# A graph network on one core: a pair's marks in one bf16 comparison, all count stores on one queue, and a rebuilt stretch behind the last chunk

### What does this kernel compute?

```python
q = (node_attr @ Wq).reshape(n, H, DQ // H)                    # n 3125, H 8, DQ 64
x_src = node_attr[src]
k = _conv_per_edge(x_src, edge_attr, edge_sh, ...)             # (x_src * g @ Wlin) * rad
v = _conv_per_edge(x_src, edge_attr, edge_sh, ...)
alpha = jnp.einsum('ehq,qk,ehk->eh', q[dst], Wdot, k)
amax = jax.ops.segment_max(alpha, dst, num_segments=n)
ealpha = jnp.exp(alpha - amax[dst])
denom = jax.ops.segment_sum(ealpha, dst, num_segments=n)
out = segment_sum((ealpha / denom[dst])[..., None] * v, dst) @ Wout
x = _layernorm(x + out)
for i in range(3):
    h = x + jax.ops.segment_sum(x[src], dst, num_segments=n)
    ...                                                        # two matrices, relu, batch norm
```

### Which lines change?

- Marks: a pair's four pair marks become one comparison of two bf16 tensors, 125 x 1000, whose innermost four elements are the pair's two steps and two halves; the four place marks that VectorE makes for every second pair become one of 125 x 500. TensorE reads the marks with a step of four elements.
- Stores: those of the second pair leave ScalarE's queue for SyncE's, and four buffers take the place of two for the narrowed counts.
- Behind the last chunk: the query blocks of 23 steps and the rows of most are loaded ahead; ScalarE alone copies the turned scores (four banks) and the weights (three banks), where it took turns with VectorE; the forward scan goes in five pieces, each behind its copies; the subtraction goes in six pieces for four; GpSimd clears the sums; the first eight loads of values wait only for the subtraction.

```diff
-    PIECES = [(0, 4), (4, 7), (7, 10), (10, 13)]
+    RELAID = [(0, 4), (4, 7), (7, 10), (10, 13)]
+    SCANNED = [(0, 4), (4, 7), (7, 10), (10, 12), (12, 13)]
+    PIECES = [(0, 1), (1, 4), (4, 7), (7, 10), (10, 12), (12, 13)]
...
-        iota_pair = sb("iota_pair", [128, PW], F16)
+        place_no = sb("place_no", [128, P, 2 * JA], BF16)
+        pair_no = sb("pair_no", [128, PW, 2 * JA], BF16)
...
-        ohp = bufR[0:P, 500:1500].bitcast(BF16).rearrange("p (k t j c) -> p k t j c", k=2, t=2, j=JA)
+        ohp = bufR[0:P, 500:1500].bitcast(BF16).rearrange("p (k c t j) -> p k c t j", k=2, t=2, j=JA)
+        ohl_0 = bufR[0:P, 0:250].bitcast(BF16).rearrange("p (c t j) -> p c t j", t=2, j=JA)
...
+            def numbers(of, m, n):
+                return of[:, bass.ds(2 * m, 2), :].rearrange("p t j -> p (t j)").unsqueeze(1).to_broadcast([P, n, 2 * JA])
 
             def mark(m, k):
                 dve.wait_ge(s_counted, m + 1)
-                for t in range(2):
-                    for j in range(JA):
-                        if k == 0:
-                            dve.tensor_scalar(ohl[:, k, t, j, :], iota_p[0:P, :], loA[:, bass.ds(2 * m + t, 1), j], None, ALU.is_equal)
-                        oh_pair = dve.tensor_scalar(ohp[:, k, t, j, :], iota_pair[0:P, :], pairA[:, bass.ds(2 * m + t, 1), j], None, ALU.is_equal)
-                oh_pair.then_inc(s_marked, 1)
+                if k == 0:
+                    dve.tensor_tensor(ohl_0.rearrange("p c t j -> p c (t j)"), place_no[0:P, :, :], numbers(lo_bf, m, P), ALU.is_equal)
+                dve.tensor_tensor(ohp[:, k, :, :, :].rearrange("p c t j -> p c (t j)"), pair_no[0:P, :, :], numbers(pair_bf, m, PW),
+                                  ALU.is_equal).then_inc(s_marked, 1)
...
-                        mm = pe.matmul(bank[4][0:P, t * PW:(t + 1) * PW], lhsT=ohl[:, k, t, j, :], rhs=ohp[:, k, t, j, :],
+                        mm = pe.matmul(bank[4][0:P, t * PW:(t + 1) * PW], lhsT=ohl[:, k, t, j, :] if k else ohl_0[:, :, t, j], rhs=ohp[:, k, :, t, j],
                                        start=(j == 0), stop=(j == JA - 1))
...
@@ ScalarE @@
-                for m, k, seen in pairs:
-                    if k == 1:
-                        puts(m, k)
...
@@ SyncE: stores @@
-                for m, k, seen in pairs:
-                    if k == 0:
-                        puts(m, k)
+                if pairs:
+                    puts(pairs)
...
@@ SyncE: blocks and rows ahead @@
+            def tail_blocks(some):
+                for s in some:
+                    b = sp.value_load(walkB[0:1, 1, s:s + 1], min_val=0, max_val=NB - 1)
+                    sp.dma_start(q_tail[:, s - NC - 1, :], q_table[bass.ds(b, 1)][0]).then_inc(s_q_tail, 16)
...
+            for n, (s, m, home, at) in enumerate(DL_TAIL):
+                sp.dma_start(dl_tail[home][:, at:at + m, :].rearrange("p s e -> p (s e)"),
+                             rows_in_line[s * GE:(s + m) * GE].partition_broadcast(128)).then_inc(s_dl_tail[n], 16)
...
@@ VectorE: steps behind the last chunk @@
-            with dve.Fori(IT, SB // 2 - 1) as i:
-                for q in range(2):
-                    one_hot(i + q, 1 - q, 2 * i + q + 1)
-                    alpha(2 * i + q, 2 * NC, bank[1 - q])
+            for s in range(NC, SB):
+                if s + 1 < SB:
+                    tail_one_hot(s + 1)
+                scores(s, c[s % 4], 2 * NC, bank[1 - s % 2])
+                c_now = c[s % 4]
+                if s % 4 == 3 and s + 1 < SB:
+                    c = chunks_of(s + 1)
+                add_scores(s, c_now)
...
-            for k in range(0, CG, 2):
-                dve.wait_ge(s_alT, k + 1)
-                dve.tensor_copy(al[:, k * GE:(k + 1) * GE].rearrange("c (p j) -> c j p", j=G),
-                                bank[0][:, 0:GE].rearrange("c (j p) -> c j p", j=G)).then_inc(s_alc, 1)
...
-            link(dve.tensor_tensor_scan(run, pen[:, 0:CE], al, BIG, ALU.add, ALU.max))
+            for a, b in SCANNED:
+                e = slice(a * GE, b * GE)
+                dve.wait_ge(s_ala, b)
+                link(dve.tensor_tensor_scan(run[:, e], pen[:, e], al[:, e], run[:, a * GE - 1:a * GE] if a else BIG, ALU.add, ALU.max))
...
@@ ScalarE: copies of the turned scores; the weights alike @@
-            for k in range(1, CG, 2):
+            for k in range(CG):
                 act.wait_ge(s_alT, k + 1)
                 act.copy(al[:, k * GE:(k + 1) * GE].rearrange("c (p j) -> c j p", j=G),
-                         bank[1][:, 0:GE].rearrange("c (j p) -> c j p", j=G)).then_inc(s_ala, 1)
+                         bank[4 + k % 4][:, 0:GE].rearrange("c (j p) -> c j p", j=G)).then_inc(s_ala, 1)
...
@@ GpSimd @@
+            pool.wait_ge(s_sub, len(PIECES))
+            pool.memset(acc, 0.0).then_inc(s_acc0, 1)
+            pool.wait_ge(s_eTa, CG)
```

More of the change, by code:

```diff
@@ L136, in gnn @@
         keep = mark_mem[0:P, 0:SA]
-        loA, pairA = (mark_mem[0:P, c:c + JA * SA].rearrange("p (s j) -> p s j", j=JA) for c in (SA, SA + JA * SA))
+        loA = mark_mem[0:P, SA:SA + JA * SA].rearrange("p (s j) -> p s j", j=JA)
+        lo_bf, pair_bf = (mark_mem[0:P, c:c + JA * SA // 2].bitcast(BF16).rearrange("p (s j) -> p s j", j=JA)
+                          for c in (SA + JA * SA, SA + JA * SA * 3 // 2))
         dstB = sb("dstB", [P, SB, G])
@@ L194, in gnn @@
         cnt = bufR[0:P, 2500:3500].rearrange("p (k t c) -> p k t c", k=2, t=2)
-        cnt_bf_rows = bufR[:, 3500:4000].bitcast(BF16).rearrange("p (k t c) -> p k t c", k=2, t=2)
-        cnt_bf = cnt_bf_rows[0:P]
+        cnt_bf_rows = [a.rearrange("p (t c) -> p t c", t=2) for a in (bufR[:, 3500:3750].bitcast(BF16), bufR[:, 3750:4000].bitcast(BF16),
+                                                                      bufP[:, 4900:5400], bufP[:, 5400:5900])]
+        cnt_bf = [rows[0:P] for rows in cnt_bf_rows]
         cnt_res_rows = bufR[:, 4000:4500].bitcast(BF16).rearrange("p (k t c) -> p k t c", k=2, t=2)
@@ L250, in gnn @@
         s_idx_x, s_idx0, s_idx = sem("s_idx_x"), sem("s_idx0"), sem("s_idx")
+        s_q_tail = sem("s_q_tail")
+        s_dl_tail = [sem(f"s_dl_tail{n}") for n in range(3)]
         s_dl_rows, s_dl_st, s_ohT, s_q_edges, s_reduced, s_half = (sem(n) for n in ("s_dl_rows", "s_dl_st", "s_ohT", "s_q_edges", "s_reduced", "s_half"))
@@ L259, in gnn @@
         s_cnt0, s_away, s_placed, s_marked, s_counted, s_taken, s_narrowed, s_dropped = (sem(n) for n in ("s_cnt0", "s_away", "s_placed", "s_marked", "s_counted", "s_taken", "s_narrowed", "s_dropped"))
[L260 removed]
+        s_adj_st = [sem(f"s_adj_st{r}") for r in range(4)]
+        s_adj_res_st = [sem(f"s_adj_res_st{k}") for k in range(2)]
         s_afree = sem("s_afree")
         s_dpair0, s_dpair, s_pen_rows, s_pen_st, s_pen, s_not_first, s_not_last = (sem(n) for n in ("s_dpair0", "s_dpair", "s_pen_rows", "s_pen_st", "s_pen", "s_not_first", "s_not_last"))
[L264 removed]
+        s_relaid, s_alT, s_ala = (sem(n) for n in ("s_relaid", "s_alT", "s_ala"))
         s_endsd, s_endT, s_carT, s_rowE = (sem(n) for n in ("s_endsd", "s_endT", "s_carT", "s_rowE"))
[L266 removed]
+        s_sub, s_exp, s_eT, s_eTa = (sem(n) for n in ("s_sub", "s_exp", "s_eT", "s_eTa"))
+        s_acc0 = sem("s_acc0")
         s_values_ld = [sem(f"s_values_ld{u}") for u in range(NV)]
@@ L293, in within, with two_pairs, slot_ago, slot_on @@
             return not isinstance(g, int) or g < NC
-        def two_pairs(g):
-            return [(2 * g, 0, g), (2 * g + 1, 1, g)]
+        def two_pairs(i, q):
+            g = 2 * i + q
+            return [(2 * g, 0, g, 2 * q, i), (2 * g + 1, 1, g, 2 * q + 1, i)]
         def one_pair(i, q):
-            return [(2 * i + q + TWO, q, i + TWO // 2)]
+            return [(2 * i + q + TWO, q, i + TWO // 2, q, i)]
+        def slot_ago(i, q):
+            return (i, 0) if q else (i - 1, 1)
+        def slot_on(i, q):
+            return (i + 1, 0) if q else (i, 1)
         def by_row(a):
@@ L385, in _, with windows_of, put, puts @@
             over_sp = {}
-            def windows_of(m):
-                return nc.values_load_multi_w_load_instructions(goal[0:1, bass.ds(2 * m, 2)], engines=[mybir.EngineType.SP],
+            def windows_of(m, n):
+                return nc.values_load_multi_w_load_instructions(goal[0:1, bass.ds(2 * m, n)], engines=[mybir.EngineType.SP],
                                                                 min_val=0, max_val=NWA + DUMMY - 1)[1]
[L391 to L400, removed]
-                for t in range(2):
-                    put(w[t], k, t)
-                with sp.If(over_sp["reg"]):
-                    sp.wait_ge(s_dropped, m + 1)
+            def put(w, t, table, rows, landed):
+                sp.dma_start(table[:, bass.ds(w, 1), :].rearrange("p o c -> p (o c)"), rows[:, t, :]).then_inc(landed, 16)
+            def puts(pairs):
+                w = windows_of(pairs[0][0], 2 * len(pairs))
```

(141 more changed lines are left out.)

95 lines of the change are left out of this document (43 added, 52 removed).

### Where does the old version spend its time?

One profiled execution on the slowest core, in us unless ns is written; L12 is line 12 of the kernel. 1 busy time (PEld: TensorE's weight loads), 2 busy tenths in 40 slices (PEclk: granted clock), 3 DMA queues, 4 the chain that ended last, 5 costly groups with the idle time before them and its releaser, 6 DMA issues.

```text
span 2632.8 us, 73674 instructions
## 1 busy us (share of the span) xinstructions
PE 2101.1 (80%) x15819; PEld 1686.7 (64%) x15819; DVE 1930.3 (73%) x5711; ACT 1343.1 (51%) x2995; POOL 1445.5 (55%) x1458
## 2 busy tenths in 40 slices
PE   3258888888888888888888888854499997989895
PEld 2147777777777777777777777753377774444443
DVE  4769999999999999999998777756777775020204
ACT  1048888888888888888887666610100002010101
POOL 4347777777777777777777777700188880000000
PEclk9579999999999999999999999965699998999897
DMA  3445455555555555555555444434277773434331
GB/s 70 53 95 137 129 134 132 131 135 130 131 128 134 128 132 134 130 137 131 131 130 131 116 113 116 114 89 67 75 223 224 224 202 147 159 147 159 142 153 38
DMA packets 395386, 344.09 MB, mean 131 GB/s; under 512 B 284796, under 2 KB 325184, under 8 KB 392639
## 3 DMA queue, kind: packets, MB, share of 16 engines
q1 hardware_dynamic: 252175, 233.47, 32.9%
q0 software_dynamic: 69056, 54.09, 9.1%
q10 hardware_dynamic: 74096, 55.77, 7.4%
HBM read 236.91 MB, written 105.21 MB: 130 GB/s over the span
## 4 chain that ended last, share of the span: by engine, by line
DVE 31%; PE 30%; issue 19%; DVEq 13%; DMA 3%; POOL 2%; ACT 1%; SPq 1%; ACTq 0%; POOLq 0%
PE bank L1087 12%; PE bank L970 7%; DVE bufR L1355 6%; DVE bufR L1367 4%; DVE bufR L1354 3%; DVEq L1530 3%; DVE qk L1332 3%; PE bank L958 3%; PE bank L960 2%; DVE bufP L1527 2%; DVEq L1355 2%; DVE bufA L1312 1%; DVE bufR L1362 1%; DVEq L1354 1%; POOL bufA L562 1%
## 5 line engine op out<-in xcount | busy, mean ns | idle before, releaser
L572 POOL DMA_INDIRECT xg<-in_x_dram,idx_slot x800 | 978.1, 1223 | 423.5 <-PE bank L940 269.5
L958 PE MATMUL bank<-W2c,bufA 128*125 128x192 f32 x1600 | 412.9, 341 | 25.5 <-DVE bufP L1317 24.0
L1355 DVE TENSOR_SCALAR bufR<-iota_pair,mark_mem 125x250 bf16<-125x250 f16 x1424 | 389.8, 316 | 0.0
L970 PE MATMUL bank<-bufR 125*125 125x250 bf16 x1424 | 230.3, 284 | 193.1 <-DVE bufR L1355 105.6
L614 POOL TENSOR_TENSOR bufA<-bufR,alpha_em 125x544 f32<-125x544 f32 x224 | 247.5, 1111 | 213.9 <-issue 185.4
L960 PE MATMUL bank<-Wlv,bufA 128*125 128x128 f32 x1600 | 360.2, 308 | 0.0
L958 PEld LDWEIGHTS bank<-W2c,bufA 128*125 128x125 f32 x1600 | 261.8, 197 | 70.9 <-issue 49.2
L970 PEld LDWEIGHTS bank<-bufR 125*125 125x125 bf16 x1424 | 148.4, 137 | 247.8 <-issue 141.8
L959 PEld LDWEIGHTS bank<-Wlk,bufA 128*125 128x125 f32 x1600 | 293.9, 196 | 0.0
L1053 PE MATMUL bank<-bufA 125*125 125x136 f32 x1792 | 259.6, 289 | 24.5 <-DVE bufP L1527 17.3
L959 PE MATMUL bank<-Wlk,bufA 128*125 128x64 f32 x1600 | 271.1, 252 | 0.0
(11 more groups left out here) (232 smaller groups left out, 3950.5 us busy)
## 6 DMA issues: line engine op xcount, KB each, us to landing
v_table<-bufP SPq DMA_DIRECT2D x200, 272.0 KB
bufR<-v_table SPq DMA_DIRECT2D x112, 272.0 KB, 3.0
bufR<-v_table ACTq DMA_DIRECT2D x112, 272.0 KB, 3.1
alpha_em<-adj SPq DMA_DIRECT2D x9, 3125.0 KB, 11.0
bufA<-adj SPq DMA_DIRECT2D x9, 3125.0 KB, 9.8
bufR<-local_dst SPq DMA_DIRECT2D x224, 125.0 KB
adj<-bufR SPq DMA_DIRECT2D x358, 62.5 KB
adj<-bufR ACTq DMA_DIRECT2D x356, 62.5 KB
```

Source lines behind the costliest of these rows:

```text
L572: pool.indirect_dma_start(xg[:, q * G + j, :], None, x, bass.IndirectOffsetOnAxis(ap=idx_slot[:, q, j:j + 1], axis=0)).then_inc(s_x_rows[q ...
L958: pe.matmul(pair_bank(j // 2)[:, j % 2, 0:DK + D], lhsT=hidT[:, q, e], rhs=W2c[:, :], start=True, stop=True)
L970: mm = pe.matmul(bank[4][0:P, t * PW:(t + 1) * PW], lhsT=ohl[:, k, t, j, :], rhs=ohp[:, k, t, j, :], start=(j == 0), stop=(j == JA - 1))
L1355: oh_pair = dve.tensor_scalar(ohp[:, k, t, j, :], iota_pair[0:P, :], pairA[:, bass.ds(2 * m + t, 1), j], None, ALU.is_equal)
```

### How long did it take before?

| | |
|---|---|
| time, median of 3 runs | 2626.07 us (2624.59 to 2631.98) |
| the profiled execution's own time, and its span | 2634.57 us, 2632.8 us |
| PE busy | 2101.1 us (80%) |
| DVE busy | 1930.3 us (73%) |
| ACT busy | 1343.1 us (51%) |
| POOL busy | 1445.5 us (55%) |
| marks on DVE: L1355, 125x250, x1424 | 389.8 us, 316 ns each |
| marks on DVE: L1354, 125x125, x712 | 217.6 us, 308 ns each |

### What happened to the run time?

The edit cost 2.6% of the run time.

| | before | after |
|---|---|---|
| time, median | 2628.85 us (2624.59 to 2631.98, 4 runs) | 2695.88 us (2693.64 to 2699.75, 4 runs) |
| the profiled execution's own time, and its span | 2634.57 us, 2632.8 us | 2699.75 us, 2698.0 us |
| PE busy | 2101.1 us (80%) | 2292.4 us (85%) |
| DVE busy | 1930.3 us (73%) | 1755.8 us (65%) |

The change makes the kernel slower: ratio 1.0258, 95% interval 1.0235 to 1.028. VectorE is freed of 175 us and TensorE works 191 us more.

The account below looks back on a forecast made before the run. In two-pair chunks VectorE was taken as nearly gapless, TensorE and ScalarE almost as full, with TensorE's 0.56 us wait capping the gain. 85 + 10 + 26 + 16 = 137 us less gave 2490 us, between 2435 and 2580.

Parts of the forecast that it names:

- The marks on VectorE: Two-pair chunks: twelve comparisons of 2.35 us become three of about 1.5 us, freeing 0.8 us of VectorE.
- The rival that the prediction named first: Two-pair chunks: bf16 comparison no faster per element than f32 multiplication, marks 3.2 us, chunk 0.6 us longer; slower 0.12.
- The gain of a chunk: TensorE's 0.56 us wait before the first count goes: 0.55 x 156 = 85 us in the two-pair chunks.
- slower reads: Rival in the two-pair chunks: TensorE reads the interleaved marks more slowly; no size of its own; slower 0.12.
- 2678 us: Whole kernel if a rival holds: 2626 + 94 - 42 = about 2678 us; slower 0.12.
- The stores that leave ScalarE's queue keep ScalarE from becoming the next limit: Two-pair chunks: moving stores off ScalarE's queue lets the chunk gain, 85 us in all, come through.
- The 44 one-pair chunks: The 44 chunks with one pair of marks: about 0.25 us saved in each, 10 us together.
- The 24 steps behind the last chunk: Between last chunk and relaying: rows and blocks loaded ahead, about 2 us a step, 48 us for 74, 26 us less.
- The scan in pieces, the copies and the early loads: Up to the first weighting: scan in pieces hides some 8 us, the rest about 8 us more, 16 us together.

### Why was the prediction wrong?

The prediction was 2490 us and faster, the kernel took 2696 us and was slower by 2.6%. The main cause of the outcome: the two-pair chunks went from 7.88 to 8.55 us, 104 us over 155 distances, because two parts of the change each made a new limit above 8.3 us: marks that TensorE reads more slowly, and a queue on SyncE that issues too much.

- **The marks on VectorE: right.** Twelve comparisons of 2.35 us were forecast to become 1.5 us; three comparisons took 1.59 us. The rival that the prediction named first, a comparison that goes no faster per element than an f32 multiplication, did not come true: 1000 bf16 elements took 670 ns, 500 f32 elements 668 ns.
- **The gain of a chunk was taken to be TensorE's 0.56 us wait for the marks: the step that failed.** The wait went as forecast (between 600 and 1200 us from 43.3 us in 70 waits to 6.3 us in 10), but the step took the count's products to be as long as before. They read their moving operand with a step of four elements, and took 408 ns for 284 each, 1.05 to 1.14 us for 0.64 a pair, twice a chunk. With the new marks alone in the kernel before, the time was 2723.7 us and the chunk 8.52 us; with a step of two elements in place of four the products took 290 ns. The prediction did name slower reads as a rival and gave slower a chance of 0.12. That its 2678 us for that side lies close is luck: the price was worked out from a slower comparison on VectorE, and at 0.6 us a chunk, where its own terms (3.2 us for 2.35) give 0.8.
- **The clock, which the prediction left out.** The granted clock fell to 0.93 of full speed in these chunks where it was 0.99 (2.4 GHz but for short stretches at 1.2). In the 60 chunks through which it held, 8.00 us passed, in the other 95 it was 8.90; before, 132 held at 7.80. Had it fallen in as few chunks as before (23 of 155), the mean would be about 8.13 us, an estimate from these means: so some 0.25 us of the 0.67 a chunk go with the slower reads at full clock, which took back more than VectorE's saving brought, and some 0.42 us with the falls. The stores have no part in this: with the new marks alone it held through 64 chunks at 8.01 us and 91 others took 8.87. Why it falls more often is not settled.
- **How far apart elements may lie.** The Trainium skill, page "SBUF — State Buffer", section "Door 1: The DMA port swizzle (why `[64,N]` ≈ `[32,N]`)", says that two accesses to a line of 16 bytes give full bandwidth, so that bf16 could be read with a step of up to eight elements for free. Here a step of two is free, and with a step of four, two elements to such a line, four products took 1.05 to 1.14 us for 0.64, so the measurement decides.
- **"The stores that leave ScalarE's queue keep ScalarE from becoming the next limit": wrong the other way round.** They made SyncE the limit. With the marks put back the kernel still took 2680 us and a chunk 8.37 us: SyncE's line of loads and stores took 8.4 us a round, so that the edge attributes came late and ScalarE waited 1.7 us at a time for them (110 us in 66 waits between 600 and 1200 us). With half of the stores given back to ScalarE as well, that wait was gone, the chunk 7.91 us and the time 2604 us. Four stores held the line for 2.13 us and reading their places some 2.0 us before that; before the change SyncE had only 1.0 us a chunk to spare. The prediction never added up SyncE's line. The Trainium skill, page "DMA: Bandwidth & Descriptors", section "Issuing engines are not separate DMA queues", says that issuing from several engines saves only the time on the sequencer, which it calls usually small relative to the transfer. Here that time set the pace and was worth 0.46 us of a chunk (8.37 to 7.91).
- **The two causes hide each other.** Putting only the marks back gained 15 us, since SyncE's 8.37 us stood right behind TensorE's 8.5. With both out of the way (a step of two elements, stores shared) the same idea took 2482 us, a chunk of 7.32 us: the gain that the prediction had put at 0.55 us a chunk was there. That 2482 lies so near 2490 is luck in part: the one-pair chunks then gave 37 us where 10 were forecast, and the stretch from the last chunk to the first weighting 26 us (157 to 131) where 42 were.
- **The 44 one-pair chunks: met by luck.** 10 us forecast, 9.8 us measured (7.75 to 7.52 us each). With a step of two elements and the same stores a one-pair chunk took 7.04 us, so the slower reads had taken back most of a gain that was larger than forecast. SyncE's line is no limit there: with the old marks the chunk took 7.73 us with all stores on it and 7.72 us with half.
- **The 24 steps behind the last chunk: mis-sized.** 26 us forecast, 6.7 measured. 22 of the steps took 1.93 us each, as assumed, but 13.4 us pass between the last chunk's scores and those of the first step and 8.4 us to the second: 23 block loads hold SyncE's line for 5.1 to 6.3 us in each of the last four chunks, and the rows, issued behind all of them, land 20 us after the last chunk's scores. That is read from the trace; no run moved these loads.
- **The scan in pieces, the copies and the early loads: right.** 16 us forecast, 16.8 measured. The backward scan, which follows the forward one, begins 21.3 us after the last step for 31.2 before, so 9.9 us are the pieces' and the copies' (8 forecast), and 6.9 us come behind it (8 forecast).

### What carries over to other kernels?

When a faster layout for the engine that writes a tile is chosen, price the engine that reads it: comparisons that saved VectorE 0.8 us a chunk cost TensorE 0.9 us, and halving the interleave kept 0.55 us of the saving (1.80 us for 2.35) at no cost to TensorE. A queue that issues for several engines is an engine with a time per round: add up its issues and register reads before something is moved onto it, and look at how long it waits, since that wait is all it has to spare. When undoing one part changes little, undo a second one beside it before the first is cleared: two limits of 8.4 and 8.5 us look like one from either side.

### What did the runs show of the hardware?

- TensorE's products of 125 x 250 bf16 took 284 ns in the mean with the moving operand dense, 290 ns with a step of two elements, 408 ns with a step of four. Products in a row overlap, so that four took 0.64 us dense and 1.05 to 1.14 us with a step of four; worked out from these, their starts lie (0.64 - 0.28) / 3 = 0.12 us and (1.08 - 0.41) / 3 = 0.22 us apart, about twice as far.
- Where the changed kernel ran at 1.2 GHz, four products with a step of four took 1.13 to 1.14 us, no more than at 2.4 GHz (15 counts); with the dense marks put back four products took 1.07 to 1.10 us there (14 counts). At the low clock the step costs little.
- VectorE's comparison of two bf16 tensors of 125 x 1000 took 670 ns when each operand's innermost elements lie side by side, though in groups of only four, and 1191 ns when one operand's innermost step is zero.
- A store on SyncE's queue held it for 0.53 us (four in 2.13 us), and a block load with the register read in front of it for about 1 us (six in 5.85 us).
